# Decoder layer on one core: when the feed-forward's weights, statistics and third product are done

**Profile.** One profiled execution on the slowest core, in us unless ns is written; L12 is line 12 of the kernel. 1 busy time (PEld: TensorE's weight loads), 2 busy tenths in 40 slices (PEclk: granted clock), 3 DMA queues, 4 the chain that ended last, 5 costly groups with the idle time before them and its releaser, 6 DMA issues.

```text
span 1260.6 us, 17586 instructions
## 1 busy us (share of the span) xinstructions
PE 1186.7 (94%) x6672; PEld 959.2 (76%) x6672; DVE 753.4 (60%) x1268; ACT 497.2 (39%) x854; POOL 416.0 (33%) x382
## 2 busy tenths in 40 slices
PE   5999999999998999999999999985999999999997
PEld 4877777777777888888788888773777777777775
DVE  5667585775686533324543223462798878777775
ACT  4354445454464422233442232242444445444421
POOL 1255755754763000000000000151435742444422
PEclk9899999999999999999999999987999999999998
DMA  8010010102135610102510102203311112511101
GB/s 275 9 35 27 25 51 34 43 35 69 53 119 190 215 43 25 42 25 61 184 40 26 36 31 92 67 9 125 117 51 51 50 51 68 167 50 51 34 17 67
DMA packets 50188, 87.03 MB, mean 69 GB/s; under 512 B 4544, under 2 KB 16832, under 8 KB 50112
## 3 DMA queue, kind: packets, MB, share of 16 engines
q1 hardware_dynamic: 50112, 86.00, 20.9%
HBM read 69.21 MB, written 16.78 MB: 68 GB/s over the span
## 4 chain that ended last, share of the span: by engine, by line
PE 74%; DVE 10%; POOL 6%; ACT 4%; issue 4%; DMA 1%; SPq 0%; ACTq 0%; POOLq 0%; DVEq 0%
PE work L175 14%; PE work L177 13%; PE work L176 13%; PE score L175 4%; PE score L177 4%; PE score L176 4%; PE score L2337 3%; PE score L2338 3%; PE score L2339 3%; PE work L1665 2%; PE score L1123 2%; PE work L2337 2%; DVE fg L2205 2%; PE work L2339 2%; PE work L2338 2%
## 5 line engine op out<-in xcount | busy, mean ns | idle before, releaser
L1547 DVE TENSOR_TENSOR pt_l<-work,pt_h 128x512 fp32r<-128x512 f32 x64 | 43.9, 689 | 173.8 <-ACT pt_h L1472 173.8
L1445 POOL TENSOR_TENSOR xr<-xr,bv_row 128x512 f32<-128x512 f32 x16 | 21.4, 1340 | 355.2 <-DMA xr<-x_scratch 355.2
L2015 POOL TENSOR_TENSOR hid<-fg,hid 128x512 fp32r<-128x512 f32 x48 | 81.6, 1718 | 111.1 <-ACT hid L2079 111.1
L497 POOL TENSOR_TENSOR probs<-probs,band 128x544 f32<-128x544 f32 (+1 forms) x64 | 90.8, 1419 | 73.6 <-ACT probs L628 73.3
L2337 PE MATMUL score<-fxt,w_hl 128*128 128x512 f32 x222 | 88.3, 398 | 22.6 <-ACT fg L2073 14.6
L1472 ACT CAST pt_h<-work 128x512 fp32r<-128x512 f32 x64 | 37.3, 587 | 181.8 <-PE work L1665 181.8
L175 PE MATMUL score<-ct_h,x_q_h 128*128 128x512 f32 x256 | 103.0, 402 | 1.6 <-DVE ct_l L1541 1.0
L175 PE MATMUL work<-cn,pt_h 128*128 128x512 f32 x256 | 101.8, 398 | 0.0
L177 PE MATMUL score<-ct_h,x_q_l 128*128 128x512 f32 x256 | 100.2, 391 | 0.0
L177 PE MATMUL work<-cn,pt_l 128*128 128x512 f32 x256 | 99.9, 390 | 0.0
L176 PE MATMUL score<-ct_l,x_q_h 128*128 128x512 f32 x256 | 99.8, 390 | 0.0
(11 more groups left out here) (235 smaller groups left out, 3005.1 us busy)
## 6 DMA issues: line engine op xcount, KB each, us to landing
x_stage<-in_ctx_t SPq DMA_DIRECT2D x16, 512.0 KB, 4.4
x_stage<-in_ctx_n SPq DMA_DIRECT2D x16, 512.0 KB, 4.2
w_stage<-in_wg_t SPq DMA_DIRECT2D x12, 512.0 KB, 3.6
w_stage<-in_wu_t SPq DMA_DIRECT2D x12, 512.0 KB, 4.0
wd_raw<-in_wd_t SPq DMA_DIRECT2D x12, 512.0 KB, 3.5
x_in<-in_x SPq DMA_DIRECT2D x16, 256.0 KB, 2.7
xs<-in_x SPq DMA_DIRECT2D x4, 1024.0 KB, 5.4
x_scratch<-xs SPq DMA_DIRECT2D x4, 1024.0 KB, 4.9
```

The source lines that it names most:

```text
L497: PL.tensor_tensor(probs[:, n % 2, :, 0:w], probs[:, n % 2, :, 0:w], band[:, c0:c0 + w].unsqueeze(1).to_broadcast([P, HPG, w]), ALU.mult). ...
L1547: V.tensor_tensor(pt_l[:, 4 * c:4 * c + 4, :], src.rearrange("p (k q) -> p k q", q=P), pt_h[:, 4 * c:4 * c + 4, :].bitcast(F32), ALU.subtr ...
L2015: PL.tensor_tensor(hid[:, q, 1, :], g[:, q, :], hid[:, q, 0, :].bitcast(F32), ALU.subtract).then_inc(hidl_done, 1)
```

**Starting point.**

| what | before |
| --- | --- |
| median of 3 executions | 1262.53 us (1261.2 to 1263.52) |
| the profiled execution | 1262.78 us, span of its instructions 1260.6 us |
| mean granted TensorE clock | 0.984 |
| busy: PE, DVE, ACT, POOL | 94%, 60%, 39%, 33% |
| DVE normalisation of 8 tiles, from 817.50 | 4.67 us |
| DVE statistics (bn_stats), 8 tiles from 809.64 | 0.68 us each |
| DMA `w_stage<-in_wg_t` of the gate weights of iteration 1, issued at 860.47 | 9.14 us to landing |
| DVE low part of the down weights, L2209, last iteration, from 1241.62 | 2.28 us |
| POOL low parts of the last three hidden tiles, L2015, from 1239.42 | 5.61 us |

**Reference program.**

```python
x = x + _L0_attn_ref(_layernorm(x), qkv_w, qkv_b, out_w, out_b)     # 16 heads, dilated window
x = x + _L0_xattn_ref(_layernorm(x), ctx, ctx, Wq, bq, Wk, bk, Wv, bv)
x = x + _L0_ffn_ref(_layernorm(x), w_gate, w_up, w_down)

def _L0_ffn_ref(x, w_gate, w_up, w_down):                # w_*: int32, hidden size 1536
    wg, wu, wd = (w.astype(x.dtype) * (1.0 / 127.0) for w in (w_gate, w_up, w_down))
    gate = jnp.einsum('bsd,hd->bsh', x, wg)
    up = jnp.einsum('bsd,hd->bsh', x, wu)
    return jnp.einsum('bsh,dh->bsd', jax.nn.silu(gate) * up, wd)
```

**Change tried.** Four things move; no work is added or removed.
- The first half's tokens are loaded, and their statistics and the reciprocal roots made, in tile 9 instead of tile 14; the normalisation stays in tile 14 (`dve_norms`).
- The weights of iteration 1 (`load_w` 2 and 3) are requested before the last tile's result is stored and before the residual tokens are loaded (`sync_next`), not after them.
- In the gate half of each iteration product 3 comes ahead of product 2, on TensorE and on VectorE; the last tile's result in iteration 0 comes behind `dve_u3`.
- In the last iteration the low part of the down weights is made before the up half's fifth product is read, not at the end of the iteration.

```diff
@@ sync_program of the cross-attention
-            if isinstance(g, int) and g == NB * BT - 2:
+            if isinstance(g, int) and g == BT + 1:
                 sp.wait_ge(split_lo, len(loads))
                 sp.wait_ge(x2_stored[1], NB * BT // 4 * 16)
                 ffn.sync_x(sp)
...
             tiles(sp, b, body)
+        ffn.sync_next(sp)
         g = NB * BT
         sp.wait_ge(x2_done, g)
         sp.dma_start(x2_dram[(g - 1) * P:g * P, :], xr[:, 1, :]).then_inc(x2_stored[1], 16)
@@ dve_program
+            if isinstance(g, int) and g == BT + 1:
+                ffn.dve_x(dve)
             if isinstance(g, int) and g == NB * BT - 2:
-                ffn.dve_x(dve)
+                ffn.dve_norms(dve)
@@ ffn_programs
+    def sync_next(sp):
+        load_w(sp, 2)
+        load_w(sp, 3)
+
     def sync_rest(sp):
         load_xs(sp, 0, 0)
         load_xs(sp, 0, 1)
-        load_w(sp, 2)
-        load_w(sp, 3)
...
-    def dve_x(dve):
-        dve_stats(dve, 0)
+    def dve_norms(dve):
         for t in range(TH):
             dve_norm(dve, 0, t)
@@ dve_rest
+            dve_u3(dve, it, 0)
             if it == 0:
                 last_result()
-            dve_u3(dve, it, 0)
...
             dve_add(dve, it - 1, 7)
+            if not more:
+                dve_down(dve, it)
...
-            dve_down(dve, it)
             if more:
+                dve_down(dve, it)
                 dve_weights(dve, 2 * it + 3, 1)
@@ pe_rest
+            product(pe, it, 0, 3)
             product(pe, it, 0, 2)
             if it == 0:
                 last_project()
-            product(pe, it, 0, 3)
             down(pe, it - 1, 0)
```

More of the change, by code:

```diff
@@ L1751, in __init__ @@
     def __init__(self, **programs):
[L1752 to L1755, removed]
+        self.sync_x, self.sync_lead, self.sync_next, self.sync_rest, self.pool_x, self.pool_lead, self.pool_rest = (
+            programs[n] for n in ("sync_x", "sync_lead", "sync_next", "sync_rest", "pool_x", "pool_lead", "pool_rest"))
+        self.act_lead, self.act_rest, self.dve_x, self.dve_norms, self.dve_lead, self.dve_rest = (
+            programs[n] for n in ("act_lead", "act_rest", "dve_x", "dve_norms", "dve_lead", "dve_rest"))
         self.pe_turn, self.pe_rest = programs["pe_turn"], programs["pe_rest"]
@@ L1775, in ffn_events @@
             yield from (("x", it // (NIT // 2), NPROD - 1, 0), ("x", it // (NIT // 2), NPROD - 1, 1))
-        yield from (("p", it, 0, 2), ("p", it, 0, 3))
+        yield from (("p", it, 0, 3), ("p", it, 0, 2))
         for n in range(3):
@@ L2400, in pe_rest @@
             down(pe, NIT - 1, n)
-    return FfnPrograms(sync_x=sync_x, sync_lead=sync_lead, sync_rest=sync_rest,
+    return FfnPrograms(sync_x=sync_x, sync_lead=sync_lead, sync_next=sync_next, sync_rest=sync_rest,
                        pool_x=lambda pool: pool_roots(pool, 0), pool_lead=pool_lead, pool_rest=pool_rest,
-                       act_lead=act_lead, act_rest=act_rest, dve_x=dve_x, dve_lead=dve_lead, dve_rest=dve_rest,
+                       act_lead=act_lead, act_rest=act_rest, dve_x=lambda dve: dve_stats(dve, 0), dve_norms=dve_norms,
+                       dve_lead=dve_lead, dve_rest=dve_rest,
                        pe_turn=lambda pe, j: pe_turn(pe, 0, j), pe_rest=pe_rest)
```

**Predicted.** The prediction took TensorE as the limit, busy 39.07 of 40 us in the feed-forward, so only its idle time and slow clock could be gained; 16 + 7 + 8 - 1 = 30 us gave 1232 us, between 1225 and 1242.

**Outcome.** Change in run time: -2.4%.

The changed kernel takes 1232.63 us (median of 4 executions, 1231.21 to 1233.76) against 1262.31 us for the kernel before, run beside it: ratio 0.9764, 95% interval 0.9747 to 0.9781, about 29.7 us less. The profiled execution took 1233.76 us and its span is 1231.6 us, against 1260.6 us.

A forecast was written before the change was run, and what follows sets the result against it.

The forecast's parts named there:

- the order of products: Waits for m1 in eleven places, 7.1 and 4.6 us: another product of 6 matmuls ahead of the consumer saves 8 of 11.7.
- a loss of 1 us at the end: Last iteration: the 4.6 us wait for wd_l goes, but the last hidden tiles are delayed; no gain, perhaps 1 us lost.
- The forecast's 16 us: First Silu's 14.6 us wait, 858 to 878: weights requested ahead of the last token store land in time, saving 16 us.
- forecast at 7 us: Between tiles 14 and 15: only normalisation stays, fitting the slack; 7.5 us are lost with the clock, 7 saved.
- the short dependency that remains: Behind pt_l, where TensorE waited 6.6 us: the dependency left after moving the statistics should leave under 1 us.
- the right next limit: Down products: GpSimd's low parts of the hidden tiles come only just in time, so 8 of 11.7 us are counted.
- The step that failed: Last iteration: wd_l's 2.3 us on VectorE delay the last hidden tiles, whose low parts GpSimd makes one after another.

**Why the forecast held, and where its terms were off.**

The change took the kernel from 1262.31 to 1232.63 us, ratio 0.9764; the forecast was 1232 us from four terms, 16 + 7 + 8 - 1 = 30 us. The total held, with one term too high (the order of products) and one, a loss of 1 us at the end, that no run shows. Undone one at a time, the four moves cost 16.0, 7.2, 4.7 and -0.3 us by the medians, 27.6 us together; the ratios' intervals leave about 2 us open on each, so the rest to 29.7 us is not resolved. That the total came within 1 us is in part luck: the order of products was priced 2.4 us above what the traces show, and the loss that did not come and about 1 us of gain in the iteration behind the weights made up for most of it.

The main cause is the request order of the weights of iteration 1. With that request alone put back behind the last token store and the residual token loads, the kernel took 1248.58 us: 16.0 us of the 29.7. Before the change the load of those weights landed 9.14 us after its request, which itself came only at 860.47 us, and ScalarE, which runs in order, converts them ahead of the Silu that frees a PSUM bank; TensorE stood for 14.6 us, and over the 20 us that hold this wait and the first matmuls behind it the granted clock was 0.66 on average, between its two levels of 1.2 and 2.4 GHz. Now the load is requested at 832.11 us, 19 us before the last token store (851.28), and the wait is gone:

```profile
832.11 0.37 SPq L1925 DMA_DIRECT2D w_stage<-in_wg_t  x1
851.28 0.36 SPq L1438 DMA_DIRECT2D x_scratch<-xr  x1
853.37 0.92 SPq L1943 DMA_DIRECT2D fx<-x_scratch  x2
```

With the request placed between the store and the token loads the kernel took 1241.89 us and the 512 KB landed in 3.45 us; behind the 2 MB of tokens they took 8.89 us. TensorE's wait was 7.6 us in the first case and 14.1 us in the second, so the queue of loads and the place behind the store each made about half of it. The Trainium skill, "DMA: Bandwidth & Descriptors", section "Queues, rings and completion order", says that SyncE's requests go through one ring of its own on each DMA engine, and that their descriptors are consumed in ring order; by that, a small load behind a large one waits for it, and these landings agree. The forecast's 16 us were right, and so was the way to get them: count the matmuls that ran in the stretch at the undisturbed 0.226 us each, so that the slow clock behind the wait is in the price. The late weights cost 1 us more in the iteration that followed (341.1 us from second to last copy, against 340.1), which the forecast had not seen.

Moving the statistics to tile 9 was forecast at 7 us. With them put back between the last two tiles the kernel took 1239.86 us, so they were worth 7.2 us by the times and 7.4 to 8.3 by the traces. The wait for pt_l, the low part of the attention's probabilities, fell from 6.6 to 0.6 us, where the forecast left under 1 us for the short dependency that remains. The forecast gave no number for the room in tile 9; the trace before has it: VectorE stood idle there for 8.11 us, the statistics take 5.7 us, and in the changed kernel they ended 2.44 us before VectorE was wanted again. Between the last two tiles statistics and normalisation together had kept VectorE for 12.5 us (809.64 to 822.2 us) and made TensorE wait 6.6 us.

Taking product 3 ahead of product 2, so that TensorE does not wait for m1, ScalarE's copy of product 0, was forecast at 8 us. With the old order put back the kernel took 1237.29 us, so it is worth 4.7 us by the times and 5.6 by the traces; this is the term that was mis-sized. The forecast named the right next limit, GpSimd's low parts of the hidden tiles coming just in time for the down products, but priced it too low. There were eleven waits for m1. In nine iterations such a wait cost 1.02 us, 0.93 us idle and the rest a slower first matmul. Taking product 3 ahead removed all of it there; TensorE then arrived 1.02 us earlier at the first down product, and there waited 0.41 us idle, 0.51 us in all, for the last low part. With half of that low part left out of GpSimd's work these nine waits vanished and the stretch of the iterations shortened by another 4.6 us. So what is removed at one wait had to be compared with the slack at the next one: that slack was 0.5 us, so 0.5 of the 1.02 us came through. The other two gave little more: in iteration 1 a wait of 0.6 us for GpSimd took the place of 1.3 us for m1, and at the start of the second half 1.28 us for fxt, the low parts of the turned tokens, took the place of 1.5 us. The trace calls the new wait issue, with no releaser, in the changed kernel:

```profile
992.19 2.26 POOL L2020 TENSOR_TENSOR hid<-fg,hid 128x512 fp32r<-128x512 f32 x1
994.56 0.47 PE L175 MATMUL work<-wd_hl,hid 128*128 128x512 f32 x1 [0.40 <-issue]
```

GpSimd ends at 994.45 us and TensorE starts at 994.56.

The fourth move makes VectorE's low part of the last down weights earlier in the last iteration. Its forecast was 1 us lost, by delaying the last hidden tiles by the 2.3 us that VectorE takes for it. The step that failed is that duration. The trace of the changed kernel's last iteration:

```profile
1208.32 1.23 DVE L2214 TENSOR_TENSOR wd_hl<-wd_raw,wd_hl 128x1024 fp32r<-128x1024 int32 x1 [0.45 <-ACT wd_hl L2090]
1212.20 4.63 POOL L2020 TENSOR_TENSOR hid<-fg,hid 128x512 fp32r<-128x512 f32 x3 [6.39 <-ACT hid L2084]
```

At its early place it takes 1.23 us, not 2.28, and GpSimd's last three low parts take 4.63 us, not 5.61: the two no longer overlap. The hidden tiles are delayed all the same, by 0.93 us: GpSimd starts on those three 14.55 us after the last copy of m1, not 13.62, and makes up for it by being 0.98 us quicker. TensorE's wait is nearly the same, 4.48 us against 4.60, but what it waits for has changed: the down weights are ready at 1209.55 us, 6 us early, and GpSimd's second of the three low parts, for which the kernel's first down product waits, ends near 1215.3 us if the three are alike. With the third of them made for half of its columns the wait stayed 4.48 us. With only this move undone the kernel took 1232.32 us, no measurable difference. The last stretch was 0.9 us shorter in the changed kernel's trace, but over the kernels with the move it scatters from 33.7 to 35.1 us with the granted clock, 0.95 to 0.89, around 34.6 and 34.8 without it. So this move is worth nothing that can be shown. Of the 0.9 us, 0.12 are the shorter wait and 0.77 are TensorE's busy time for the same 108 matmuls (27.07 us before, 26.30 us after), at a granted clock of 0.90 and 0.95.

**What to carry to other kernels.**

An engine that runs in order makes a late load everybody's wait: look for requests that stand behind stores and large loads they do not need, and place them by when their buffer comes free. Price a gap by the work that ran in the stretch, at the undisturbed pace, so that the slow clock behind it is counted. When a short wait recurs in each iteration, the gain of removing it is bounded by the slack at the next wait; look up which engine finishes just in time there, with the wait gone, before counting the whole.

**What the runs showed of the hardware.**

VectorE's low part of the down weights, a 128x1024 subtraction with two operands in SBUF, runs once in each of the 12 iterations. In the traces of the kernel before, of the changed one and of the one with only this move undone, it took 1.21 to 1.23 us the four times that GpSimd was idle, and 2.28 to 2.32 us the 32 times that it ran wholly beside GpSimd's subtractions. Three of those took 4.63 us without the overlap and 5.61 us with it, in the last iteration. The Trainium skill, "SBUF — State Buffer", section "SBUF: two separate sides", calls the port pair that VectorE and GpSimd share "an **exclusive lock**, not a bandwidth split", taken also by a VectorE operation with two SBUF inputs against a GpSimd operation that reads SBUF; the times here agree, for both engines lost about 1 us, though they do not by themselves tell a lock from a shared rate. The duration of such an operation, read from one place in a trace, does not hold for another.

After the same wait of 4.48 us at the same place, the stretch to the end had a granted clock of 0.95 in one kernel and 0.89 in another, and took 33.95 and 35.07 us. What a short wait costs through the clock varied by about 1 us between the profiled executions of two kernels, and the runs do not show why.
